# Another order for the head of a two-layer transformer kernel: loads, normalisation buffers and node 0

### Which function is being tuned?

```python
# layer 0a: causal attention with low-rank K and V (2 KV groups x 32), 8 heads of 128
q = (x @ wq).reshape(B, T, 2, 4, 128)
k_lat, v_lat = x @ wk_down, x @ wv_down          # 1024 -> 2 x 32
k, v = k_lat @ wk_up, v_lat @ wv_up              # 32 -> 128
y = softmax(causal(q k^T * 128 ** -0.5)) @ v
x = layernorm(x + y @ wo)                        # "x1"

# layer 0b: six nodes of full attention over 2048 tokens
for c in range(6):
    q = ew[c, 0] * (nodes[in_q] @ We[eq] + be[eq])   # node 0: q, k and v all from x1 and one We
    k = ew[c, 1] * (nodes[in_k] @ We[ek] + be[ek])
    v = ew[c, 2] * (nodes[in_v] @ We[ev] + be[ev])
    nodes[c] = act_w[c] * mha(q, k, v, Wq[c], Wk[c], Wv[c], Wo[c]) + q
x = layernorm(x + layernorm_g_b(nodes[5]))
```

### Which lines change?

The order of the work in the head is another one, and with it the buffers that it needs:

- Eleven small constant loads become three, packed on the host; the K and V down projections come in one load. The first loads are x block 0, wq, x block 1; K and V latents of block 0 are computed ahead of the transposed wq, and the transposed wo is made among the steps of the third causal block.
- Filling work stands between the scores of the next step and the probabilities of this one, not behind both (`spread`). The causal blocks carry no fusion, one, one and a part, and the rest of four; five fusions stand among the products of node 0.
- Blocks 0 and 2 of the first layernorm use a second f32 buffer, `lnx`. It takes the place of the two bf16 source buffers (`SRC`), so that the first source of node 0 is loaded when block 2 has been stored.
- VectorE casts x1 to bf16 (`px`, 8 instructions of 128x512 for each block) into a part of the buffer for probabilities, and the bf16 store reads that; block 3 of `e0` reads it there, without HBM.
- Node 0 goes pass by pass over all four blocks, with four buffers for the result of `e0`, so each of its weights is loaded once, not twice. The `qh` of blocks 2 and 3 stand among the steps of the first attention slot.

```diff
+def spread(steps, fill):
+
+    total = sum(cost for _, cost in fill)
+    out, done, at = [], 0.0, 0
+    for k, (before, behind) in enumerate(steps):
+        out += before
+        while at < len(fill) and done + fill[at][1] / 2 <= total * (k + 1) / len(steps):
+            out.append(fill[at][0])
+            done += fill[at][1]
+            at += 1
+        out += behind
+    return out + [e for e, _ in fill[at:]]
...
 def x_projections(qb):
-    return ([(("ql", qb, g), 8) for g in range(2)] + [(("kl", qb, g), 8) for g in range(2)] + [(("vl", qb), 10)]
-            + [(("cn", qb, w), 1) for w in range(4)] + neg_chain(qb, 1))
+    return ([(("kl", qb, g), 8) for g in range(2)] + [(("vl", qb), 10)] + ([(("wql", kc), 2) for kc in range(CH)] if qb == 0 else [])
+            + [(("ql", qb, g), 8) for g in range(2)] + [(("cn", qb, w), 1) for w in (2, 3, 0, 1)] + neg_chain(qb, 1))
 def after_causal(qb):
-    return ([(("cwo", qb, m), 2) for m in range(CH)] + [(("dn", qb, m), 2) for m in range(CH)] + norm_chain(qb) + [(("x1o", qb), 0)])
+    return ([(("cwo", qb, m), 2) for m in range(CH)] + [(("dn", qb, m), 2) for m in range(CH)] + norm_chain(qb)
+            + [(("px", qb, m), 1) for m in range(CH)] + [(("x1o", qb), 0)])
...
+PREPS = [prep(f) for f in range(9)]
+GAP = [(("gap",), 8)]
...
 def first_node():
-    out = []
-    for hp in range(2):
-        blks = (2 * hp, 2 * hp + 1)
-        for b in blks:
-            out += [(("e0", b, m), 8) for m in range(CH)] + [(("qst", 0, b), 0)]
-        for b in blks:
-            out += heads_pass("kh", 0, b, []) + [(("stk", 0, b), 0)]
-        for b in blks:
-            out += [(("vh", 0, b, t, ns), 8) for t in range(4) for ns in range(2)] + [(("stv", 0, b), 0)]
-        for b in blks:
-            out += heads_pass("qh", 0, b, [])
-        out += [(("cvt", 2 * hp), 0), (("cvt", 2 * hp + 1), 0)]
-    return out + [(("km", 0), 1)] + neg_chain(4, 4)
+
+    e0 = [[(("e0", b, m), 8) for m in range(CH)] + [(("qst", 0, b), 0)] for b in range(4)]
+    kh = [heads_pass("kh", 0, b, []) + [(("stk", 0, b), 0)] for b in range(4)]
+    vh = [[(("vh", 0, b, t, ns), 8) for t in range(4) for ns in range(2)] + [(("stv", 0, b), 0)] for b in range(4)]
+    cvt = [(("cvt", k), 0) for k in range(4)]
+    norm = after_causal(3)
+    cut = norm.index((("st2", 3), 8)) + 1
+    out = weave(norm[:cut], e0[0] + e0[1]) + weave(e0[2] + PREPS[4], norm[cut:]) + e0[3] + kh[0] + kh[1]
+    out += PREPS[5] + kh[2] + kh[3] + vh[0] + PREPS[6] + vh[1] + vh[2] + vh[3] + PREPS[7] + cvt
+    last = PREPS[8]
+    qh = [heads_pass("qh", 0, b, []) for b in range(2)]
+    return out + qh[0] + [(("km", 0), 1)] + weave(qh[1], neg_chain(4, 1)) + last
...
+    if s == 0:
+        first = [e for b in range(2, 4) for e in heads_pass("qh", 0, b, [])]
+        return first + kh[:2] + neg_chain(5, 3) + kh[2:] + kn1 + stk
...
 def work_order():
-    seq = [("wql", kc) for kc in range(CH)] + [("wol", g, ns) for g in range(2) for ns in range(2)]
-    seq += [e for e, _ in x_projections(0)]
-    todo = list(range(9))
-    for qb, count in enumerate((1, 2, 3, 2)):
-        chain = (after_causal(qb - 1) if qb else []) + (x_projections(qb + 1) if qb < 3 else [])
-        preps = [e for f in todo[:count] for e in prep(f)]
-        todo = todo[count:]
-        seq += interleave(causal_steps(qb), weave(preps, chain))
-    seq += [e for e, _ in weave([e for f in todo for e in prep(f)], after_causal(3))]
+    seq = [e for e, _ in x_projections(0)]
+    wol = [(("wol", g, ns), 8) for g in range(2) for ns in range(2)]
+    fills = [x_projections(1),
+             weave(PREPS[0], x_projections(2)),
+             weave(wol + PREPS[1] + PREPS[2][:6], x_projections(3) + after_causal(0)),
+             weave(PREPS[2][6:] + PREPS[3][:8], after_causal(1) + after_causal(2)) + PREPS[3][8:]]
+    for qb in range(4):
+        seq += spread(causal_steps(qb), fills[qb])
     seq += [e for e, _ in first_node()]
...
-            many = 4 if key[0] in ("wql", "wol", "pa", "pb") else 3
-            slot = turn[many] % many
-            turn[many] += 1
-            insert(last[holder[slot]] if slot in holder else None, ("ldw", key))
+            slots = range(4) if last[key] <= until else range(3)
+            slot = min(slots, key=lambda n: (last[holder[n]] if n in holder else -1, n))
+            free = last[holder[slot]] if slot in holder else None
+            insert(max(free, base.index(("ql", 0, 1))) if slot in holder else None, ("ldw", key))
...
-            made = base.index(("x1o", 3) if node < 0 else ("nst", node, key[2]))
+            made = base.index(("x1o", 2 if key[0] == "e0" else 3) if node < 0 else ("nst", node, key[2]))
...
-            insert(base.index(("x1o", qb - 1)) if qb else None, ("ldx", qb))
-            insert(base.index(("vl", qb - 2)) if qb >= 2 else None, ("ldb", qb))
-
-        self.seq = sorted(start, key=lambda e: {"ldb": 0, "ldx": 2}.get(e[0], 1))
+            insert(base.index(("x1o", qb - 2)) if qb >= 2 else base.index(("pr", 0, 7 * qb, 0)), ("ldx", qb))
+            insert(base.index(("ql", qb - 2, 1)) - 1 if qb >= 2 else None, ("ldb", qb))
+
+        order = [("ldb", 0), ("ldw", ("wql",)), ("ldb", 1)]
+        self.seq = order + [e for e in start if e not in order]
...
+        PX = blk(Pb[:, 4096:8192])
+        Eb = [blk(qR), blk(ctxn), blk(NB), blk(qE)]
...
-            return ctxf if L < 4 else lnx
+            return ctxf if L in (1, 3) else lnx
...
-            te.wait_ge(S["d_const"], 16 * 11)
-            te.wait_ge(S["d_small"], 16 * 3)
+            te.wait_ge(S["d_small"], 16)
             te.wait_ge(S["v_ini"], 1)
...
-                    W, src, m = weight(weights_of(e)[0]), source(("e0", e[1])), e[2]
+                    W, m = weight(("e0",)), e[2]
+                    if e[1] == 3:
+                        te.wait_ge(S["v_px"], 32)
+                        src = PX
+                    else:
+                        src = source(("e0", e[1]))
...
+                elif kind == "px":
+                    qb, m = e[1], e[2]
+                    if m == 0 and qb:
+                        ve.wait_ge(S["d_x1b"], 16 * qb)
+                    ve.wait_ge(S["v_mu"], 8 * qb + m + 1)
+                    ve.tensor_copy(out=PX[:, m, :], in_=norm_input(qb)[:, m, :]).then_inc(S["v_px"], 1)
...
-                elif kind == "x1o":
-                    qb = e[1]
-                    gp.wait_ge(S["v_mu"], 8 * (qb + 1))
-                    flat = ctxf.rearrange("p c t -> p (c t)")
-                    gp.dma_start(out=x1b_t[qb], in_=flat).then_inc(S["d_x1b"], 16)
...
-                    sy.dma_start(out=x1f_t[qb], in_=ctxf.rearrange("p c t -> p (c t)")).then_inc(S["d_x1f"], 16)
+                    sy.dma_start(out=x1f_t[qb], in_=norm_input(qb).rearrange("p c t -> p (c t)")).then_inc(S["d_x1f"], 16)
+                    sy.wait_ge(S["v_px"], 8 * (qb + 1))
+                    sy.dma_start(out=x1b_t[qb], in_=Pb[:, 4096:8192]).then_inc(S["d_x1b"], 16)
                 elif kind == "ldx":
                     qb = e[1]
-                    if qb:
-                        sy.wait_ge(S["d_x1f"], 16 * qb)
-                        sy.wait_ge(S["d_x1b"], 16 * qb)
-                    sy.dma_start(out=ctxf.rearrange("p c t -> p (c t)"), in_=x_in[qb]).then_inc(S["d_xr"], 16)
+                    if qb >= 2:
+                        sy.wait_ge(S["d_x1f"], 16 * (qb - 1))
+                    else:
+                        sy.wait_ge(S["p_rg"], no[("pr", 0, 7 * qb, 0)])
+                    sy.dma_start(out=norm_input(qb).rearrange("p c t -> p (c t)"), in_=x_in[qb]).then_inc(S[f"d_xr{qb % 2}"], 16)
...
+                        if key[0] == "e0":
+                            sy.wait_ge(S["d_x1f"], 48)
```

More of the change, by code:

```diff
@@ L103, in causal_steps @@
     for k, unit in enumerate(units):
-        step = [("cs",) + units[0]] if k == 0 else []
+        before = [("cs",) + units[0]] if k == 0 else []
         if k + 1 < len(units):
-            step.append(("cs",) + units[k + 1])
-        step.append(("cp",) + unit)
+            before.append(("cs",) + units[k + 1])
+        behind = [("cp",) + unit]
         if unit[2] == 4 * qb + 3:
-            step.append(("cf", qb, unit[1]))
-        steps.append(step)
+            behind.append(("cf", qb, unit[1]))
+        steps.append((before, behind))
     return steps
@@ L251, in weights_of @@
     if kind == "e0":
-        return [("e0", e[1] // 2)]
+        return [("e0",)]
     if kind in ("qh", "kh", "vh") and e[1] == 0:
-        return [(kind, 0, e[2] // 2)]
+        return [(kind, 0)]
     if kind in ("qh", "kh", "vh", "wo", "qe"):
@@ L267, in src_of @@
     if e[0] == "e0":
-        return ("e0", e[1])
+        return ("e0", e[1]) if e[1] < 3 else None
     if e[0] == "kh" and NODES[e[1]][2] is not None or e[0] == "vh" and NODES[e[1]][4] is not None:
@@ L293, in __init__ @@
                 last[key] = pos
-        self.weight = {}
-        holder, loads, turn = {}, {}, {4: 0, 3: 0}
```

(68 more changed lines are left out.)

56 lines of the change are left out of this document (24 added, 32 removed).

### What did one profiled run look like?

How to read it: one execution, slowest core, us unless ns; L and a number is a source line. 1 busy time by engine, 2 the same in 40 slices (tenths; PEclk the granted TensorE clock), 3 DMA queues, 4 the chain that set the end, 5 groups by cost and what they waited for, 6 DMA issues and landing times.

```text
span 4334.9 us, 64765 instructions; the slowest of 8 cores (4323.2 to 4334.9 us)
## 1 busy us (share of the span) xinstructions
PE 3833.9 (88%) x20457; PEld 1615.4 (37%) x20846; DVE 1805.6 (42%) x3170; ACT 1892.2 (44%) x1975; POOL 46.4 (1%) x60
## 2 busy tenths in 40 slices
PE   3888838888999899999999999999999999998883
PEld 1333313333444334444434443444444344443331
DVE  2444434533334433433443344334433444335666
ACT  0333500025544245454445444445544455456661
POOL 0000000000000000000000000000000000000000
PEclk9999969999999999999999999999999999999997
DMA  9678556875765457677457765576665655544331
GB/s 170 111 163 175 106 124 153 138 172 138 232 194 181 151 185 197 179 217 220 160 176 218 223 176 180 185 208 177 187 193 194 166 185 175 175 151 146 127 122 58
DMA packets 289865, 735.42 MB, mean 170 GB/s; under 512 B 12688, under 2 KB 62480, under 8 KB 273680
## 3 DMA queue, kind: packets, MB, share of 16 engines
q1 hardware_dynamic: 185872, 426.47, 30.4%
q0 software_dynamic: 48384, 103.44, 16.5%
q10 hardware_dynamic: 55296, 201.35, 13.8%
HBM read 702.52 MB, written 163.58 MB: 200 GB/s over the span
## 4 chain that ended last, share of the span: by engine, by line
PE 78%; DVE 8%; DMA 7%; issue 5%; ACT 1%; DVEq 0%; another core or an unknown queue 0%; SPq 0%; ACTq 0%; POOL 0%; POOLq 0%
PE psR L580 46%; PE psS L719 14%; PE psC L734 13%; PE psM L744 4%; DMA x1b<-ctxf 2%; DMA vh<-ST 1%; DVE ctxf L1002 1%; DMA SRC<-x1b 1%; DMA Wr<-attn_wqT 1%; PE psR L588 1%; DVE NB L901 1%; DMA kh<-ST 1%; ACT Pb L1078 1%; PE psS L641 1%; DVE QH L784 1%
## 5 line engine op out<-in xcount | busy, mean ns | idle before, releaser
L1078 ACT ACTIVATE Pb<-psS,negC 128x1024 bf16<-128x1024 f32 x1536 | 1659.0, 1113 | 1599.6 <-PE psS L719 1135.7
L719 PE MATMUL psS<-QH,KV 128*128 128x512 bf16 x3010 | 909.6, 382 | 39.4 <-ACT Pb L1078 28.1
L734 PE MATMUL psC<-Pb,KV 128*128 128x512 bf16 x3003 | 906.4, 382 | 21.1 <-DVE ctxf L978 15.6
L734 PEld LDWEIGHTS psC<-Pb,KV 128*128 128x128 bf16 x3072 | 300.0, 98 | 389.8 <-issue 38.5
L719 PEld LDWEIGHTS psS<-QH,KV 128*128 128x128 bf16 x3072 | 280.7, 98 | 433.3 <-issue 154.1
L580 PE MATMUL psR<-SRC,Wr 128*128 128x512 bf16 x1508 | 363.7, 385 | 52.8 <-DMA SRC<-x1b 39.5
L580 PE MATMUL psR<-ctxn,Wr 128*128 128x512 bf16 x1491 | 359.4, 382 | 8.8 <-DVE ctxn L1006 5.2
L580 PE MATMUL psR<-qE,Wr 128*128 128x512 bf16 x1496 | 355.7, 381 | 4.8 <-DVE QH L784 1.4
L580 PE MATMUL psR<-NB,Wr 128*128 128x512 bf16 x1489 | 351.7, 379 | 6.6 <-DVE NB L1019 1.3
L968 DVE CAST ST<-psR 128x512 bf16<-128x512 f32 x192 | 132.6, 692 | 421.1 <-PE psR L580 405.9
L1045 ACT ACTIVATE Pb<-psS,negC 128x512 bf16<-128x512 f32 (+3 forms) x320 | 172.8, 626 | 236.4 <-PE psS L641 236.4
(11 more groups left out here) (135 smaller groups left out, 2446.7 us busy)
## 6 DMA issues: line engine op xcount, KB each, us to landing
Wr<-cvt SPq DMA_DIRECT2D x68, 2048.0 KB, 13.0
KV<-kh ACTq DMA_DIRECT2D x192, 512.0 KB, 5.0
KV<-vh ACTq DMA_DIRECT2D x192, 512.0 KB, 5.6
Wr<-fus SPq DMA_DIRECT2D x36, 2048.0 KB, 11.5
kh<-ST SPq DMA_DIRECT2D x24, 1024.0 KB, 23.8
vh<-ST SPq DMA_DIRECT2D x24, 1024.0 KB, 16.9
qR<-qsp SPq DMA_DIRECT2D x24, 1024.0 KB, 16.9
qsp<-qE SPq DMA_DIRECT2D x22, 1024.0 KB, 14.4
```

The costliest lines, as they stand in the source:

```text
L719: mm = te.matmul(out=psS[:, (i % 2) * 1024 + h * 512:(i % 2) * 1024 + h * 512 + 512], lhsT=Kr[U % 2][:, kt * 128:(kt + 1) * 128], rhs=qh4[ ...
L734: mm = te.matmul(out=psC, lhsT=Vr[U % 2][:, kt, :], rhs=Pf[:, i % NP, h * 512:(h + 1) * 512], start=(kt == 0), stop=(kt == 15))
L1078: ac.activation(out=Pf[:, i % NP, :], in_=psS[:, (i % 2) * 1024:(i % 2) * 1024 + 1024], func=AF.Exp, bias=negC[:, 4 + s, u:u + 1], scale=1 ...
```

### How fast was the old version?

| what | value |
|---|---|
| time, three runs | 4347.74 us median (4339.77 to 4932.1) |
| the profiled execution | 4335.93 us |
| its span, slowest core | 4334.9 us (cores 4323.2 to 4334.9) |
| mean granted TensorE clock of the cores | 0.963 to 0.965 |
| TensorE busy | 3833.9 us, 88% |
| VectorE busy | 1805.6 us, 42% |
| ScalarE busy | 1892.2 us, 44% |
| TensorE busy in the first 900 us | 652.42 us |
| DMA, whole span | 735.42 MB, mean 170 GB/s |

### What was predicted before the run?

TensorE's waits were taken to set the time in the first 900 us, its work there unchanged. Gains 25 + 15 + 57 + 5 less 10 make 92 us, from 4347.7 to about 4256 us, range 4215 to 4310 us.

### What happened to the run time?

New time over old: 0.9768, so faster.

| | before | after |
|---|---|---|
| fastest timing | 4338.56 us | 4240.42 us |
| span of the profiled run | 4334.9 us (core 0) | 4241.0 us (core 1) |
| ratio, with 95% interval | | 0.9768 (0.974 to 0.9796) |
| TensorE busy | 3833.9 us, 88% | 3881.8 us, 92% |
| VectorE busy | 1805.6 us, 42% | 1816.3 us, 43% |

The kernel is 2.3% faster: 0.0232 x 4343.76 = 101 us. (The median after, 4369.9 us of four timings, holds two in which part of the chip ran at a lower clock, 4497.73 and 4763.36 us; the ratio leaves such timings out on both sides.) The records of TensorE are not complete in either trace, so its busy time and counts are compared with care.

A forecast was written before the change was run, and what follows sets the result against it.

The forecast's parts named there:

- The middle: 550 to 900 us: two f32 buffers and the x1 cast on VectorE take 57 of 75.4 us of TensorE's waits.
- 5 us of clock: 600 to 650 us, 163 matmuls at clock 0.79 against 212 later at 1.00: filling that stretch gives about 5 us more.
- 15 to 20 us for the new dependence: Middle: wait left in the forecast because node 0's first source needs block 2 stored and reloaded, 15 to 20 us.
- The start: Kernel start: K and V latents first, wo and second x block later, so some 25 of 54.7 us of waits go.
- The masks: 0 to 550 us: filling work between scores and probabilities shrinks TensorE's causal mask waits by perhaps 15 of 42.1 us.
- The cost of the casts and of the causal stages with fewer fusions: First 900 us: 32 new VectorE casts and four causal stages with four fusions between them, not eight, lose 10 us.

### Why was the prediction right, and which of its steps were not?

The forecast was 4256 us, 2.1% faster; the kernel became 2.3% faster, about 4243 us by the ratio. The main cause is the removal of two waits of TensorE for HBM round trips around the first layernorm: 43.2 us in which VectorE had no x in its only f32 buffer, and 32.2 us in which node 0's source was read back. With one buffer, the casting store and the late read back of node 0 put back together, 78 of the 101 us were lost again (one buffer alone 42, the read back alone 34, the casting store none). The other 23 us are about what the start gained.

**The middle, forecast at 57 us of the waits and 5 us of clock, by two f32 buffers and the cast on VectorE.** Both waits went, but not all of the means forecast did it, and the size was too small. The cast did nothing: with the casting store put back alone the time did not change (0.9761). The 32.2 us went by the order, in which node 0's first source needs block 2 and not block 3: with node 0 tied to the end of the last layernorm again, cast and buffers kept, TensorE waited 38.2 us. The 43.2 us left their place by the order too: block 2 is normalised earlier, its f32 store issued 28 us ahead of the last causal product where it was 0.5 us, and even with one buffer put back the stage behind that product took the same 392 us. With one buffer VectorE waits for x inside the causal part instead, 31.4 us, and the last causal product comes 32 us later: that is where the second buffer pays. The forecast had left 15 to 20 us for the new dependence of node 0's first source on the stored block 2. That wait did not occur: block 2's bf16 store landed in 7.4 us and the first two loads of x1, issued at 402 us, in 10.1 us in the median, ahead of the last causal product at 422.8. With the idle time went low clock: between the last causal product and node 0's first score the mean granted clock rose from 0.87 to 0.97 and idle time fell from 119 to 30 us. With the moved work allowed for, that stage is 95 us shorter, 89 of it idle time, so the clock gave some 6 us. The forecast's 5 us were near that, but what they were read from, 163 matmuls in 50 us beside 212 in a later 50 us, shows idle time in the main: TensorE was busy for 24.8 us of the first 50 and for 45.4 of the second.

**The start, forecast at 25 us.** Right: the first causal score came 29 us earlier, 50.6 in place of 79.8 us, of which 4 us are wo's transposition, only moved, and TensorE waits 24.9 us for x and wq in place of 54.7 for wq and wo. No run took this part back alone; with one buffer, the casting store and the late read back put back together, the first causal score still came at 51.8 us.

**The masks, forecast to shrink by 15 of 42.1 us** (TensorE's waits for VectorE's multiplication of the exponentials with the causal mask)**.** This step failed, and in sign: the waits grew to 48.2 us. The reason given was that filling work between scores and probabilities covers the wait. But VectorE works through its queue in order, and the mask stood in it behind the eviction of that very filling work and behind pieces of a layernorm, so TensorE finished the filling work and then waited for both. With the filling work put back behind the products the time did not change (0.9758, beside 0.9768); with the mask alone moved ahead in VectorE's queue the kernel gained 51 us and the waits fell to 2.9 us. The Trainium skill, "PSUM — Partial Sum Buffer", section "Engine vs sequencer instructions", calls VectorE's queue strictly first in, first out; the trace agrees: VectorE stood idle for 3.48 us with a mask three instructions further down its queue.

**The cost of the casts and of the causal stages with fewer fusions, forecast at 10 us.** Too small: together with the masks the causal part is 24 us longer than the moved work explains, where 15 - 10 = 5 us of gain had been forecast. Part of it is clock, 0.94 before and 0.88 after on the cores of the two profiles; from 50 to 100 us it was 0.60, with TensorE busy 34.4 of 50 us. How much the clock costs was shown by the run with the mask ahead in VectorE's queue: on one core the same work took 269 us of busy time at 0.94 and 293 us at 0.86, and from 50 to 100 us the clock was 0.78, not 0.60. So the mask waits account for a good part of the low clock; why the new order lowers it against the kernel before was not isolated.

**The casts on VectorE.** 24 of the 32 taken out again changed nothing (0.9761), so they cost no time, and they gave none either: in the old order, where the next load of x waited for the casting store, the cast with a plain store was worth 28 us, 17 of them in the wait for x; in the new order it is worth nothing, since TensorE waits for no store.

The misses nearly cancel: 33 us more in the middle and 29 less in the causal part (24 lost, where 5 were to be gained); on core 5 they are 26 more and 37 less. That the sum came so much closer than its terms was luck.

### What carries over to other kernels?

Look first at the longest single waits around a buffer that must be stored and loaded again before work can go on, and ask which later work does not need that block; a second buffer and such work were worth 76 us in the new order, a faster store 28 us in the old order and nothing in the new. A wait can also move: after a reordering, look in which stage the buffer is short now. When filling work is put between a producer and a consumer, follow the small instruction between them through its own engine's queue: if it stands behind the evictions of the filling work, nothing is hidden. Removing many small waits gives more than their sum when the clock follows: 45 us of mask waits gone were 60 us of that stage.

### What did the runs show of the hardware that was not expected?

- The casting store on GpSimd's queue was not what made the read back slow: with a plain store on SyncE's queue the wait was 31.1 us, beside 32.2 us. A 2 MB f32 store and 2 MB weight loads were in flight with it both times. With node 0 tied to the layernorm it was 38.2 us, with the plain store too.
- The granted clock of the causal stage followed its pauses: 0.86 with 70 us of idle time in 363, 0.94 with 34 in 303, for the same matmuls.
